# Two transformer layers, eight cores: output turns, values and weight loads are reordered where the first attention layer drains, and the second layer's value bias moves behind the output projection

### Which function is being tuned?

```python
def _L0_attn_ref(x, wq, wk, wv, wo):          # 16 heads of 64, hidden 128, S = 1024
    q, k, v = (proj(w) for w in (wq, wk, wv))
    probs = softmax(where(causal, q @ k.T * D ** -0.5, -inf))
    return merge(probs @ v) @ wo.T
def _L0_ffn_ref(x, weight_q, weight_scale, bias):
    x_scale = max(abs(x).max(-1), 1e-6) / 127
    return (clip(round(x / x_scale), -128, 127) @ weight_q.T) * x_scale * weight_scale + bias
def _L1_attn_ref(inputs, Wqkv_w, Wqkv_b, Wo_w, Wo_b, ghost):
    Q, K, V = split(inputs @ Wqkv_w.T + Wqkv_b)
    z = exp(scores - max(scores))
    A = (z / (sum(z) + ghost)) @ V
    return merge(A) @ Wo_w.T + Wo_b
def _L1_ffn_ref(x, ...):
    h = silu(x @ w1.T * w1_s) * (x @ w2.T * w2_s)
    return (gelu(gelu(h @ h1.T * h1_s) @ h2.T * h2_s) @ w3.T) * w3_s
x = layernorm(x + _L0_attn_ref(x)); x = layernorm(x + _L0_ffn_ref(x))
x = layernorm(x + _L1_attn_ref(x)); x = layernorm(x + _L1_ffn_ref(x))
```

### Which lines change?

- Turns of outputs: the first half of the heads (eight of 16) is complete for every tile long before the rounds end. Before, this half was turned for four tiles at the start of the drain, and for the other four later. Now four are turned in the last round (round 31), evacuated by ScalarE ahead of that round's exponentials, and three at the start of the drain, evacuated by VectorE. This takes seven homes in memory in place of four.
- The values of the last three rounds ("av") stand between the two projections of each part of the output, or just ahead of them, in place of in front of each part.
- The second layer's value weights are loaded in round 12 into memory of their own (that of four pairs' weights, by then turned), its query and key weights in round 1. Their two turns, their maximum ("bounds") and the scale of the values stand earlier.
- The normalisations of the first half, the quantized product and the addition of the output bias change places by some steps, and so do shares of tiles between ScalarE and VectorE.
- The value bias is no longer broadcast, split and added to the values. The sums of probabilities of each head, divided by the sums with the ghost term ("kept"), are turned and multiplied with the bias as the output weights project it ("bias_wo", eight small multiplies), as one more multiply for each of two tiles in the last projection.

```diff
 LATE = ROUNDS - 4
+QK_ROUND, WV_ROUND = 1, 12
 BIG, LITTLE = 0, 1
...
             if n == ROUNDS:
-                steps += [("hi", n - 1), ("drain", 0), ("table", ACT.Sqrt), ("av", m - 1, 1), ("norm1h", m - 1)] + turned_early()
-            steps += [("av", m, e) for e in range(2)]
-            steps += ([("norm1h", m)] if n < ROUNDS + 2 else []) + output(0, n - ROUNDS)
+                steps += [("bounds", 1)] + turned_early(range(4, 7), "D", [4, 5, 0])
+                steps += [("av", m - 1, 1), ("norm1h", m - 1), ("hi", n - 1), ("drain", 0)]
+            steps += output(0, n - ROUNDS)
             continue
...
         steps += [("hi", n - 1)] if n else []
-        steps += [("s1", n, LITTLE)] + values[1] + [("exp1", n, BIG)]
+        steps += [("s1", n, LITTLE)]
+        steps += [("big_free",)] + turned_early(range(4), "A", [0, 1, 2, 3]) if n == ROUNDS - 1 else []
+        steps += values[1] + [("exp1", n, BIG)]
         steps += [("neg1", n, LITTLE, e) for e in range(2)] + [("exp1", n, LITTLE)]
...
             steps.append(("scale", 0))
+        if n == 4:
+            steps.append(("round_weights",))
         steps += [("now",) + s[1:] for s in (early[0:2] if n == 0 else early[3 * n + 1:3 * n + 2])]
-        if n == 4:
-            steps.append(("bv_top",))
     return steps + [("heads_end", 0)] + output(0, LAG)
...
-    steps = [("heads", 1)]
+    steps = []
     early, late = value_items(1, [0], None), value_items(1, [1], None)
...
             if n == PAIRS:
-                steps += [("hi2", n - 1), ("drain", 1), ("table", ACT.Sqrt)]
+                steps += [("hi2", n - 1), ("drain", 1), ("table", ACT.Sqrt), ("item", "bw", (), "A", OUT_RING)]
             steps += [("av2", m, 0), ("av2", m, 1), ("norm2h", m)]
...
         if n < SECOND_LAG:
-            steps += [("neg2", n, LITTLE, e) for e in range(2)] + ([("scale", 1)] if n == 0 else []) + qkw2 + now[:1]
+            steps += [("neg2", n, LITTLE, e) for e in range(2)] + qkw2 + now[:1]
             steps += [("s2", n + 1, BIG), ("neg2", n + 1, BIG, 0), ("exp2", n, BIG, 1)] + now[1:]
...
-def turned_early():
-
-    return [("item", "oT", (0, t, 0), "D", OUT_RING) for t in DONE_ORDER[:4]]
+def turned_early(places, who, places_banks):
+
+    return [("item", "oT", (0, DONE_ORDER[i], 0), who, [bank]) for i, bank in zip(places, places_banks)]
...
         last = ffn_weights(("h2",), OUT_RING)
-        return oT(0) + oT(1) + proj[:1] + last[:2] + proj[1:] + [("held",) + s[1:] for s in last[2:]]
+        return oT(0) + oT(1) + [("item", "keptT", (), "A", OUT_RING)] + proj[:1] + last[:2] + proj[1:] + [("held",) + s[1:] for s in last[2:]]
     first, second = DONE_ORDER[2 * part:2 * part + 2]
-    turn = [("item", "oT", (0, t, half), "A", OUT_RING) for t in (first, second) for half in range(part < 2, 2)]
+    turn = [("item", "oT", (0, t, half), "A", OUT_RING) for t in (first, second) for half in range(t != DONE_ORDER[7], 2)][::-1]
+    turn.sort(key=lambda step: DONE_ORDER.index(step[2][1]))
     proj = [("item", "proj", (0, t), "D", OUT_RING) for t in (first, second)]
     wv = [("item", "wv", (1, j), "AD", OUT_RING) for j in range(2)]
-    xq, ql = [("item", "xq", (0,), "A", OUT_RING)], [("item", "ql", (0,), "D", OUT_RING)]
+    m = ROUNDS - LAG + part
     if part == 0:
-        return turn + proj[:1] + [("bias_parts",)] + proj[1:]
+        return turn + [("table", ACT.Sqrt), ("av", m, 0)] + proj[:1] + [("av", m, 1), ("norm1h", m)] + proj[1:]
     if part == 1:
-        return turn + proj + [("item", "wq", (0,), "D", OUT_RING)]
+        return turn + wv + [("av", m, 0)] + proj[:1] + [("scale", 1), ("av", m, 1), ("norm1h", m)] + proj[1:] \
+            + [("item", "wq", (0,), "D", OUT_RING)]
     if part == 2:
-        return [("stats", 1, 0)] + turn[:2] + [("norm", 1, 0), ("norm1h", ROUNDS - 1)] + turn[2:] + [("quant", 0)] + wv \
-            + proj[:1] + xq + proj[1:]
-    return ql + turn + [("stats", 2, 0)] + proj[:1] + [("norm", 2, 0)] + proj[1:]
+        return [("stats", 1, 0)] + turn + [("norm", 1, 0)] + proj[:1] + [("av", m, e) for e in range(2)] \
+            + [("quant", 0), ("norm1h", m)] + proj[1:]
+    return turn + [("item", "xq", (0,), "A", OUT_RING)] + proj[:1] + [("item", "ql", (0,), "D", OUT_RING), ("stats", 2, 0)] + proj[1:]
...
-    xT = [("item", "xT", (1, h), "AD", WIDE_RING) for h in range(2)]
-    xq, ql = [("item", "xq", (1,), "A", WIDE_RING)], [("item", "ql", (1,), "D", WIDE_RING)]
-    steps = [("stats", 1, 1), ("norm", 1, 1), ("quant", 1)] + xT[:1] + warm(0, 3) + xq + [("pick", 0)] + ql + warm(1, 3)
-    steps += [("stats", 2, 1), ("item", "qkw2", (0,), "AD", WIDE_RING), ("norm", 2, 1), ("table", ACT.Exp)]
-    steps += [("held", "k2", (0, 0), "AD", WIDE_RING), ("pick", 1)] + xT[1:] + [("rest", "k2", (0, 0), "AD", WIDE_RING)]
-    steps += [("item", "xsT", (0,), "AD", WIDE_RING), ("item", "k2", (0, 1), "AD", WIDE_RING), ("item", "q2", (0,), "AD", WIDE_RING)]
-    return steps + [("item", "qkw2", (1,), "AD", WIDE_RING), ("bounds", 1)]
+    ring = WIDE_RING
+    xT = [("item", "xT", (1, h), "AD", ring) for h in range(2)]
+    xq, ql = [("item", "xq", (1,), "A", ring)], [("item", "ql", (1,), "D", ring)]
+    qkw2 = [("item", "qkw2", (p,), "AD", ring) for p in range(2)]
+    steps = [("stats", 1, 1), ("norm", 2, 0), ("norm", 1, 1), ("quant", 1)] + xT[:1] + warm(0, 3) + xq + [("pick", 0)] + ql + warm(1, 3)
+    steps += [("stats", 2, 1)] + qkw2[:1] + [("norm", 2, 1), ("table", ACT.Exp)]
+    steps += [("held", "k2", (0, 0), "AD", ring), ("pick", 1)] + xT[1:] + [("rest", "k2", (0, 0), "AD", ring)]
+    steps += [("item", "xsT", (0,), "AD", ring), ("item", "k2", (0, 1), "AD", ring), ("item", "q2", (0,), "AD", ring)]
+    return steps + [("heads", 1)] + qkw2[1:]
...
         slot_mask = sb("slot_mask", [P, 3 * BANK], BF16, att)
-        bv_bc = sb("bv_bc", [P, E], F32, att)
+        kept = sb("kept", [P, QT, H], F32, att)
+        keptT = sb("keptT", [P, NQ], F32, att)
+        bias_wo = sb("bias_wo", [P, P], F32, att)
+        sb("kept_end", [P, E - QT * H - NQ - P], F32, att)
         w_vo = sb("w_vo", [P, TB, P], F32, att)
...
-        bv_parts, bv_hi = q_hi[1], q_lo[1]
-
         def oT_of(layer, t):
-            return oT_homes[DONE_ORDER.index(t) % 4 if layer == 0 else 3 - 3 * t]
+            return oT_homes[DONE_ORDER.index(t) % 7 if layer == 0 else 3 - 3 * t]
+
+        wv_home = [w_vo[:, :, :], w_qk[:, :, :, :].rearrange("p a i n -> p (a i) n")]
...
             bias = a["L1_attn_Wqkv_b"]
-            load(bv_bc[:, :], row(bias[2 * E:3 * E]).to_broadcast([P, E]), small_w)
             load(bo_bc[:, :], row(a["L1_attn_Wo_b"]).to_broadcast([P, P]), small_w)
...
-                        sp.wait_ge(filled, c.item)
+                        sp.wait_ge(filled, turned_wo if w[0] else c.item)
                         sp.wait_ge(tops_ready, w[0] + 1)
...
                         turned_wo = c.item
+                    if kind == "qkw" and w == (3,):
+                        turned_pair = c.item
                 elif step[0] == "hi":
...
                         sp.dma_start(pT_job[:, 3 * e + n % 3, :, :], hl_of(n, e), transpose=True).then_inc(turned_of(n, e), 16)
-                    if n == ROUNDS - 1:
-
-                        sp.wait_ge(filled, turned_wo)
+                    if n == WV_ROUND:
+
+                        sp.wait_ge(filled, turned_pair)
                         load_values(1)
+                    if n == QK_ROUND:
                         for i in range(2):
...
-                    for i in range(2):
-                        load(b_qk[:, i, :], bias[i * E:(i + 1) * E].rearrange("(c p) -> p c", p=P), column_w, scattered=True)
+                    for i in range(3):
+                        load(b_qkv[:, i, :], bias[i * E:(i + 1) * E].rearrange("(c p) -> p c", p=P), column_w, scattered=True)
                 elif step[0] == "hi2":
...
             ordered(nc.gpsimd.memset(v_all[:, :, :, D:D + 2], 1.0))
-            ordered(nc.gpsimd.memset(raw(shares[:, :]), 1.0 / D))
+            ordered(nc.gpsimd.memset(bv_blocks[:, :, :], 0.0))
             ordered(nc.gpsimd.memset(slot_mask[:, BANK:2 * BANK], 0.0))
...
-                pool.wait_ge(small_w, 16 * 8)
+                pool.wait_ge(small_w, 16 * 7)
                 nc.gpsimd.tensor_scalar(late[:, :], flags[:, 1, :], MASKED, None, ALU.mult).then_inc(slots_made, 1)
...
                                             ALU.mult, ALU.add).then_inc(slots_made, 1)
+
+                pool.wait_ge(slots_made, 1 + TB)
+                pool.wait_ge(column_w, 16 * 7)
+                places = bv_blocks[:, :, :].rearrange("p c h -> p (c h)")
+                for e in range(2):
+                    r = slice(e * D, (e + 1) * D)
+                    nc.gpsimd.tensor_copy(places[r, e:P:H + 2], b_qkv[r, 2, :]).then_inc(bias_placed, 1)
+                    pool.wait_ge(bias_placed, e + 1)
...
                     pe.wait_ge(wv_in, 16 * (layer + 1))
```

(84 more changed lines are left out.)

### Where does the old version spend its time?

How to read it: one execution, slowest core, us unless ns; L and a number is a source line. 1 busy time by engine, 2 the same in 40 slices (tenths; PEclk the granted TensorE clock), 3 DMA queues, 4 the chain that set the end, 5 groups by cost and what they waited for, 6 DMA issues and landing times.

```text
span 398.9 us, 10435 instructions; the slowest of 8 cores (398.0 to 398.9 us)
## 1 busy us (share of the span) xinstructions
PE 319.7 (80%) x3837; PEld 255.2 (64%) x3837; DVE 293.7 (74%) x777; ACT 288.4 (72%) x425; POOL 232.7 (58%) x203
## 2 busy tenths in 40 slices
PE   1668788988978897989796998648799999597793
PEld 1446466666766776767676887236467777487692
DVE  0376798897988898898976488867778888445622
ACT  1377889999898999999995344144989999933532
POOL 3005669788788899899999210100598788930000
PEclk9979899999999999999998999877999999989698
DMA  5350789999899899999999950007799999970000
GB/s 153 87 111 2 168 158 186 200 226 203 179 213 198 190 224 173 228 237 225 221 204 208 189 156 2 1 0 185 212 211 148 198 173 161 163 170 0 2 0 13
DMA packets 215409, 59.62 MB, mean 149 GB/s; under 512 B 204736, under 2 KB 213824, under 8 KB 215360
## 3 DMA queue, kind: packets, MB, share of 16 engines
q1 hardware_dynamic: 215360, 58.96, 77.9%
HBM read 8.49 MB, written 0.13 MB: 22 GB/s over the span
## 4 chain that ended last, share of the span: by engine, by line
PE 45%; DVE 20%; ACT 12%; issue 8%; DMA 7%; POOL 6%; SPq 0%; DVEq 0%; POOLq 0%; ACTq 0%
PE big L877 6%; POOL hl_job L670 5%; DMA pT_job<-hl_job 4%; PE small L713 4%; ACT p_job L1077 3%; DVE p_job L1220 3%; PE small L715 3%; PE big L930 3%; PE small L714 3%; PE av L884 3%; PE small L877 3%; PE big L804 2%; DVE q_lo L1124 2%; DVE k_lo L1153 2%; ACT hl_job L1075 2%
## 5 line engine op out<-in xcount | busy, mean ns | idle before, releaser
L670 POOL TENSOR_TENSOR hl_job<-p_job,hl_job 128x128 f16<-128x128 f32 (+7 forms) x128 | 160.2, 1290 | 31.6 <-DVE hl_job L1348 17.6
L1077 ACT ACTIVATE p_job<-p_job,neg_max 128x128 f32<-128x128 f32 (+7 forms) x128 | 92.1, 763 | 0.8 <-DVE neg_max L1220 0.8
L1220 DVE CUSTOM_DVE_ANT_0 p_job<-big,mask 128x1024 f32<-128x1024 f32 (+3 forms) x64 | 64.8, 1019 | 9.8 <-PE big L877 7.0
L1075 ACT ACTIVATE hl_job<-p_job,neg_max 128x1024 f16<-128x1024 f32 (+3 forms) x64 | 62.9, 983 | 8.6 <-DVE neg_max L1220 5.5
L685 POOL TENSOR_TENSOR hl_two<-probs,hl_two 128x1024 f16<-128x1024 f32 (+1 forms) x32 | 52.8, 1656 | 20.1 <-issue 12.9
L884 PE MATMUL av<-v_all,pT_job 128*128 128x65 f16 x576 | 60.1, 194 | 4.0 <-DMA pT_job<-hl_job 4.0
L884 PEld LDWEIGHTS av<-v_all,pT_job 128*128 128x128 f16 x576 | 52.8, 97 | 16.2 <-issue 13.8
L885 PE MATMUL av<-v_all,pT_job 128*128 128x64 f16 x576 | 59.7, 195 | 0.0
L886 PE MATMUL av<-v_all,pT_job 128*128 128x65 f16 x576 | 59.5, 193 | 0.0
L886 PEld LDWEIGHTS av<-v_all,pT_job 128*128 128x128 f16 x576 | 53.5, 99 | 0.0
L885 PEld LDWEIGHTS av<-v_all,pT_job 128*128 128x128 f16 x576 | 53.4, 98 | 0.1
(11 more groups left out here) (336 smaller groups left out, 884.7 us busy)
## 6 DMA issues: line engine op xcount, KB each, us to landing
h_nat<-in_L_ffn_h_w SPq DMA_DIRECT2D x2, 1024.0 KB, 11.4
pT_job<-hl_job SPq DMA_TRANSPOSE x64, 5.0
w_qk<-in_L_attn_Wqkv_w SPq DMA_DIRECT2D x2, 512.0 KB, 8.6
w_nat<-in_L_ffn_w_w SPq DMA_DIRECT2D x3, 256.0 KB, 8.4
x_tok<-in_x SPq DMA_DIRECT2D x2, 256.0 KB, 5.1
w_vo<-in_L_attn_wv SPq DMA_DIRECT2D x1, 512.0 KB, 7.8
bv_bc<-in_L_attn_Wqkv_b SPq DMA_DIRECT2D x1, 512.0 KB, 7.1
w_vo<-in_L_attn_wo SPq DMA_DIRECT2D x1, 512.0 KB, 3.7
```

Source lines behind the costliest of these rows:

```text
L670: nc.gpsimd.tensor_tensor(hl_of(n, e)[:, WIDTH + columns.start:WIDTH + columns.stop], p_of(n, e)[:, columns], hl_of(n, e)[:, columns], ALU ...
L1075: nc.scalar.activation(hl_of(n, e)[:, columns], place, ACT.Exp, scale=-1.0, bias=bias).then_inc(hi_act, 1)
L1077: nc.scalar.activation(place, place, ACT.Exp, scale=-1.0, bias=bias).then_inc(exp_done, 1)
L1220: nc.vector.tensor_tensor_reduce(out=p_of(n, e)[:, columns], in0=(big, small)[size][e][:, 0:keys], in1=mask[:, S - keys:S], scale=-SCALE, ...
```

### How long did it take before?

| | |
|---|---|
| median of 2 runs | 404.88 us (403.82 to 405.94) |
| profiled execution, its own time | 401.68 us |
| span of its slowest core | 398.9 us (all cores 398.0 to 398.9) |
| busy: PE / DVE / ACT / POOL | 319.7 / 293.7 / 288.4 / 232.7 us |
| weight loads on TensorE (overlap PE) | 255.2 us |
| DMA queue of loads and transposes | 58.96 MB, 77.9% of 16 engines' span |

### What did the forecast say?

TensorE and one load were taken to bound the stretch between the attention layers. Terms 2.2 + 1.8 + 1.8 + 1.0 - 1.0 - 0.5 = 5.3 us off 404.9 gave 399.6, leaned to 399.0 us, range 394.5 to 403.5.

### Faster or slower?

Run time went up by 0.69%.

| | kernel before | changed kernel |
|---|---|---|
| median | 403.38 us (33 runs) | 406.51 us (34 runs) |
| ratio to before, 95% interval | | 1.0069 (1.0052 to 1.0087) |
| span by core in the profiled execution | 398.0 to 398.9 us | 398.3 to 405.2 us |

The changed kernel is slower by 0.7%, about 2.8 us, and its cores end up to 7 us apart. I had forecast 399.0 us, 5.9 us less than the first median of 404.9.

The account below looks back on a forecast made before the run.

Parts of the forecast that it names:

- The wait for the value weights goes: Between the attention layers: loading the second layer's value weights in round 12 removes TensorE's wait for them, gaining 2.2 us.
- Three turns fewer in the full stretch: Between the attention layers: three fewer turns of about 0.6 us each in TensorE's saturated stretch, gaining an estimated 1.8 us.
- The bias leaves the value projection: Second layer's value projection: 16 bias matmuls, 3.7 us of TensorE, go; half counted, gaining 1.8 us.
- The scale is ready early: Second layer's values: the scale ScalarE waits 1.8 us for is worked out much earlier, counted as 1.0 us gained.
- The bias behind the output projection: Near the second drain: multiplies, a turn and evacuation, plus a small VectorE multiply for each of eight pairs, costing 1.0 us.
- The early loads: First layer's rounds: 1.5 MB loaded among the transposes may cost 0.5 us.
- The way to the other side: Last-round evacuations delay ScalarE's exponentials and early loads hold up transposes: about 408 us; no chance of its own given.

### Why was the prediction wrong?

**The main cause of the slower outcome** is one step that the new order put in a bad place. VectorE works out the scale of the second layer's values between the two projections of the drain's second part; for it, it waits 2.6 to 3.4 us on seven cores (1.6 us on the eighth) for a reduction on GpSimd, and the normalisation of round 30, its turns and its projection wait behind it. With this one step moved to the last part of the drain, and everything else of the change kept, the time went from 1.0069 (1.0052 to 1.0087) to 0.9982 (0.9952 to 1.0011) of the kernel before, and the stretch from the mask of round 31 to the first layer's last projection from 41.5 to 38.2 us; the kernel before takes 39.9 us. Of those 3.3 us, TensorE's idle time in the stretch gives 1.5 (7.3 to 5.8 us, mean of the cores). The rest fits its clock: with the wait it spent 3.9 us of the stretch at the lower level, without it none, and 3.9 us at half speed are an estimated 1.9 us of lost work.

This wait explains why the kernel became slower, but not the whole miss. Without it the kernel is level with the one before, where the forecast had 5.3 us to gain. The stretch to the last projection is then 1.7 us shorter than before, but the next one, to the first mask of the second attention, is 1.8 us longer (26.7 against 24.8), so from the mask of round 31 on the whole reordering gains nothing: 64.8 us both times. The terms below say where the rest went.

The reduction is late although its input is ready. GpSimd comes to it only behind the first attention's last parts and the masks of the second layer. On core 5 the trace then has two MODIFY_POOL_CONFIG instructions at 223.9 us, right behind GpSimd's last copy, and the reduction at 229.66 us, 5.8 us later; over the eight cores the distance is 5.8 to 6.6 us. The Trainium skill, GPSIMD Engine Reference, section "Instruction dispatch", says that the first call to a freshly loaded GpSimd kernel also pays about 6 us for loading its code; the trace agrees (6.08 us on the chain of core 3). In the kernel before the same pair of instructions ran at 252 to 256 us, 15 to 16 us ahead of the reduction, while GpSimd waited for its input anyway, so the time was hidden. No run put the reduction ahead of the masks, so what that would give is not shown.

**The prediction, step by step.** Its sum started from 404.9 us, the median of two runs; 33 runs of the same kernel gave 403.4 us, so the base alone was 1.5 us too high.

1. *The wait for the value weights goes, 2.2 us.* The wait went, but it stood on one core alone. 2.2 us was the wait of core 5, the one that the page shows, with no other at that place. TensorE waits, core 4 of the kernel before, 228 to 245 us:

```profile
PE big L815 <- DVE xq_bf L1387: 0.9, 1, 0.9
PE small L804 <- ACT oT L991: 0.5, 1, 0.5
```

   No wait for the weights at all, as on all cores but core 5. What these seven show there is a gap of 0.9 us in front of the turn of the quantized product (`xq_bf`), which has another cause, and taking away the wait for the weights does not take it away. It could help only where the slowest core is the one that waits, and the eight spans lay within 0.9 us of each other.

2. *Three turns fewer in the full stretch, 1.8 us.* With the early turns added to the bias change the stretch from the mask of round 31 to the first layer's last projection took 39.5 us in place of 39.7: worth 0.2 us. TensorE's idle time in the stretch fell only from 6.1 to 5.7 us (mean of the cores). The gap of 2.4 to 3.4 us behind the last scores (seven cores) was filled, but on most cores two of 0.8 to 1.6 us opened in the next few us, and on all one of 1.2 to 2.0 us some 28 us on.

3. *The bias leaves the value projection, 1.8 us.* Right in kind, a little small: the eight pairs took 67.7 us before and 65.4 us with the bias change alone, 2.3 us less.

4. *The scale is ready early, 1.0 us.* Under the old order of the drain, with the weights loaded, turned and scaled early, the eight pairs did gain 1.5 us (64.9 to 63.4 us). But I only asked who waits for the scale, not whom VectorE keeps waiting while it waits for GpSimd: the term has no price for that wait, and it cost the 3.3 us above. This is the step that turned the sign.

5. *The bias behind the output projection, 1.0 us.* The second layer's last projection took 8.6 us before, 10.8 us with the bias change alone and 11.4 us in the changed kernel: it cost 2.2 and 2.8 us, in two parts. The work itself is 1.2 us: on every core and in every run with that work where the clock stays high the last projection takes 9.8 to 9.9 us, against 8.6 us before. The rest is the clock. Core 5, 360 to 364 us, kernel before and then changed kernel:

```profile
360.00:364.00 4.00, 3.93 (x36) 3.73 (x35) 1.53 (x3) 1.20 (x2) 0.00 (x0) 1.00 0.00 0
```

```profile
360.00:364.00 4.00, 4.00 (x22) 3.90 (x23) 1.05 (x2) 1.34 (x3) 0.00 (x0) 0.57 0.00 0
```

   The same 4 us let 36 matmuls through at a granted clock of 1.00 and 22 at 0.57. Before, TensorE stood still from 346 to 348 us, and its low stretch of 3.4 us came at 349.7 us, in the stage ahead of the last normalisation of values, which took 19.0 us in both kernels. In the changed kernel it was busy 1.42 us of those 2 us, then 1.38 us of the 2 us up to 356 us, and in the next 2 us the clock is down to 0.65 and stays low into the last projection: 3.4 us of the stage at the low level on five cores, with 11.0 to 11.2 us for the stage. With the added multiplies left out the last projection took 8.6 us again, and the low stretch was back in its old place. The clock's part varies with the kernel and the core, though: with the bias change and the early turns alone, no core had a low stretch in the last projection, and all eight took 9.8 us. The Trainium skill, TensorE: Matmul & The Clock Gate, section "Part 1: The HAM clock gate", names two levels, 1.2 and 2.4 GHz, and activity as what releases the throttle; the trace agrees, as 2 us windows here read 1.00 before the fall (354 to 356 us) and 0.50 within it (358 to 360 us), and the 0.57 is a window that holds mostly the lower one.

6. *The early loads, 0.5 us.* They cost the rounds about 2.4 us. The kernel before and the two experiments with late loads took 188.2, 188.9 and 187.7 us from the mask of round 0 to that of round 31; the changed kernel and four experiments with its loads in rounds 1 and 12 and no broadcast bias took 190.2 to 191.6 us. Most of it is lost in rounds 12 to 22 (57.4 to 58.1 us against 59.3 to 60.7), where a load of 512 KB puts the transposes off by about 3 us. With the loads moved back under the old order the rounds won 2.7 us and the second attention lost 1.5. On the mean of the cores the profiled execution was 2.7 us shorter (395.2 against 397.9 us), but the timed runs, which go by the slowest core, stayed level (0.9960 against 0.9955). What the loads cost in the end is therefore not settled closer than 0 to 3 us.

7. *Not in the sum.* The second normalisation of the first half stood ahead of the first layer's last projection and now stands between the statistics and the normalisation of the second half, on VectorE's chain. From that projection to the first mask of the second attention the changed kernel takes 26.6 us, the kernel before 24.8, and the two kernels with the early loads and the old order of the drain 25.2 and 25.5 us. Those also put back the place of the quantized product, so the 1.1 to 1.4 us belong to both moves, and the remaining 0.4 to 0.7 us stays open. TensorE's wait for the normalised tiles there, kernel before (core 3) and changed kernel (core 3):

```profile
PE small L719 <- ACT x_tok L1058: 1.3, 1, 1.3
```

```profile
PE small L738 <- ACT x_tok L1095: 5.4, 1, 5.4
```

   It is 5.4 us on every core of the changed kernel. Not all of it is lost, as a wait of 2.0 us behind it, for the quantized product, is gone: TensorE's idle time in that stage is 10.1 us against 8.9.

The range (394.5 to 403.5 us) failed with the sum. The way to the other side that I named, early loads that hold up the transposes, was real in its second half, about 2 of the 8.2 us that the four slower stages of the changed kernel lost (rounds 2.0, stretch to the last projection 1.6, stretch behind it 1.8, second layer's last projection 2.8). The wait that mattered was not named.

### What carries over to other kernels?

A step moved off one path is moved onto another: ask not only who waits for its result, but what stands behind it on its own in-order engine while it waits for its input. Size a wait from all cores, not from the slowest core's page, and size a load put "into the shadow" of a stage by whether that stage's own DMA queue has room. Work put where TensorE stood still may move a fall of its clock into the next stage, so price a stage at both levels.

### What did the runs show of the hardware?

- The reduction over partitions takes GpSimd 0.37 us, but it starts 5.8 us or more behind the configuration instruction, and the next ordinary GpSimd operation follows 7 us or more behind it (24.36 us to 33.06 us in the first layer of the kernel before, where the profile shows no other wait). Between the configuration and the reduction the time can be hidden, if GpSimd has to wait for the input anyway.
- The second layer's last projection, same work: 9.8 to 9.9 us with the clock high throughout, 10.9 to 11.2 us with 3.4 us of it low, 11.9 to 12.5 us with 5.6 to 6.8 us low. Within one kernel the cores differ in this, and with them the slowest core, which sets the time.
- A 512 KB load ahead of DMA transposes of the same queue put their issue off by 2.7 us behind round 12 (4.2 us against 1.5) and by 3.2 us behind round 8 (5.3 against 2.1), and the delay took five to six rounds of about 6 us to go.
